# A new joint order of all engines' steps, nine landing places for loads, low parts last in the first layer tile, and constant matmuls ahead of TensorE's operands

**Profiler page.** How to read it: one execution, slowest core, us unless ns; L and a number is a source line. 1 busy time by engine, 2 the same in 40 slices (tenths; PEclk the granted TensorE clock), 3 DMA queues, 4 the chain that set the end, 5 groups by cost and what they waited for, 6 DMA issues and landing times.

```text
span 198.8 us, 2522 instructions
## 1 busy us (share of the span) xinstructions
PE 167.4 (84%) x932; PEld 140.9 (71%) x932; DVE 127.0 (64%) x233; ACT 57.8 (29%) x87; POOL 59.5 (30%) x89
## 2 busy tenths in 40 slices
PE   0038798974485999599999999999999999999993
PEld 0021343343384998495999699879987999999993
DVE  5594221789999988799556982796294278551221
ACT  2027614993420671750206001500340020020000
POOL 8365000079159055304600630071015006400000
PEclk9999999999979999999999999999999999999999
DMA  6996445942796694011001100110101011011011
GB/s 181 380 419 195 167 148 159 369 149 85 224 384 209 216 349 186 0 64 45 0 0 64 45 0 22 44 45 0 64 0 45 0 64 41 0 68 41 0 64 41
DMA packets 9611, 22.74 MB, mean 114 GB/s; under 512 B 1024, under 2 KB 5120, under 8 KB 9600
## 3 DMA queue, kind: packets, MB, share of 16 engines
q1 hardware_dynamic: 9456, 22.58, 32.0%
q10 hardware_dynamic: 144, 0.01, 0.0%
HBM read 18.39 MB, written 4.19 MB: 114 GB/s over the span
## 4 chain that ended last, share of the span: by engine, by line
PE 65%; DVE 18%; ACT 8%; issue 5%; POOL 2%; DMA 1%; DVEq 0%; POOLq 0%; ACTq 0%
PE bank_t L824 16%; PE bank_s L824 13%; PE bank_f L824 12%; PE bank_a L775 8%; DVE w_lo L585 3%; PE bank_x L812 3%; ACT w_hi L437 3%; PE bank_x L759 2%; PE bank_s L831 2%; PE bank_t L831 2%; ACT ctxq L424 2%; DVE stats L533 2%; DVE q L545 2%; PE bank_q L753 2%; DMA sc<-in_scalars 1%
## 5 line engine op out<-in xcount | busy, mean ns | idle before, releaser
L351 POOL TENSOR_TENSOR var<-mv,eps 128x1 f32<-128x1 f32 x8 | 1.5, 191 | 89.3 <-DVE mv L573 89.3
L775 PE MATMUL bank_a<-ctxq,qT 128*128 128x512 f16 x96 | 24.6, 400 | 1.2 <-ACT qT L406 1.2
L824 PE MATMUL bank_f<-w_hi,xT_lo 128*128 128x360 f32 x64 | 22.1, 345 | 3.8 <-DVE w_lo L585 3.8
L824 PE MATMUL bank_s<-w_hi,xT_lo 128*128 128x400 f32 x64 | 23.5, 367 | 1.4 <-DVE xs L558 1.4
L448 ACT ACTIVATE hwT_hi<-bank_f 128x128 fp32r<-128x128 f32 x8 | 2.2, 277 | 75.3 <-PE bank_f L846 75.3
L824 PE MATMUL bank_t<-w_hi,xT_lo 128*128 128x400 f32 x64 | 22.6, 354 | 0.0
L824 PE MATMUL bank_s<-w_hi,xT_hi 128*128 128x400 f32 x64 | 22.6, 353 | 0.0
L824 PE MATMUL bank_s<-w_lo,xT_hi 128*128 128x400 f32 x64 | 22.5, 352 | 0.0
L824 PE MATMUL bank_t<-w_hi,xT_hi 128*128 128x400 f32 x64 | 22.1, 345 | 0.0
L824 PE MATMUL bank_t<-w_lo,xT_hi 128*128 128x400 f32 x64 | 22.1, 345 | 0.0
L824 PE MATMUL bank_f<-w_hi,xT_hi 128*128 128x360 f32 x64 | 20.9, 327 | 0.0
(11 more groups left out here) (114 smaller groups left out, 348.9 us busy)
## 6 DMA issues: line engine op xcount, KB each, us to landing
ring<-in_ctx SPq DMA_DIRECT2D x16, 512.0 KB, 5.8
xs<-in_x SPq DMA_DIRECT2D x7, 512.0 KB, 6.3
out_y<-xs SPq DMA_DIRECT2D x8, 312.0 KB, 2.2
xs<-in_weights SPq DMA_DIRECT2D x4, 400.0 KB, 6.1
ring<-in_weights SPq DMA_DIRECT2D x4, 400.0 KB, 3.5
out_y<-xs SPq DMA_DIRECT2D x8, 200.0 KB, 1.9
ring<-in_weights SPq DMA_DIRECT2D x4, 360.0 KB, 3.4
xs<-in_x SPq DMA_DIRECT2D x2, 256.0 KB, 3.2
```

Source lines behind the costliest of these rows:

```text
L775: return pe.matmul(attn_bank(t, n)[:, :], qT[:, t % Q_SLOTS, k, :], ctxq[:, k, n * HALF:(n + 1) * HALF], start=(k == 0), stop=(k == KC - 1))
L824: ins = pe.matmul(lbank[g][:, 0:CUTS[g + 1] - CUTS[g]], l, r[:, k, cols], start=(k == 0 and a == 0), stop=(k == KC - 1 and a == 2))
```

**Old kernel.**

| What | Before |
|---|---|
| Time, median of 3 runs | 200.35 us (200.24 to 201.5) |
| Time of the profiled execution | 200.56 us |
| Its span | 198.8 us |
| TensorE matmuls, busy | 167.4 us (84%), 932 instructions |
| TensorE weight loads, busy | 140.9 us (71%) |
| VectorE, busy | 127.0 us (64%), 233 instructions |
| ScalarE, busy | 57.8 us (29%) |
| GpSimd, busy | 59.5 us (30%) |
| Moved by DMA | 22.74 MB |
| Chain that ended last | PE 65%, DVE 18%, ACT 8%, issue 5% |

**Computes.**

```python
# _layernorm(x) = (x - mean(x)) / sqrt(var(x) + 1e-5)
def fake_quant(x, s, z):                       # codes 0 to 255
    q = jnp.clip(jnp.round(x / s + z), 0, 255)
    return (q - z) * s
# x: (2, 512, 1024), ctx: (2, 1024, 1024)
x = x + tanh(g_xattn[0]) * matmul(fake_quant(_layernorm(x), s1, z1), fake_quant(ctx, s2, z2))
xn = _layernorm(x)
base = einsum('bsd,od->bso', xn, W_base) + b_base          # 1024 -> 1024
weights = sparsemax(einsum('bsd,ed->bse', xn, W_router) + b_router)   # 8 experts
h = einsum('bsd,edr->bser', xn, lora_A)                    # rank 16
x = x + tanh(g_ffn[0]) * (base + einsum('bser,bse,ero->bso', h, weights, lora_B))
```

**Modification.** Loads get nine landing places: the ring's five and those of x tiles 4 to 7. A table, `landing`, says what lands where and in which turn. SyncE, GpSimd, ScalarE, VectorE and TensorE get new lists, written out step by step, with finer steps: half tiles in `turn_x`, `xT_high`, `xT_low` and `add_attention`; `route` cut in three; the addition of the row and column terms apart from the moments. VectorE rounds two chunks of the first context in place of four and ScalarE six; the split of weights between VectorE and GpSimd changes by item. The scaling of the bias goes from VectorE to ScalarE, and the zeroing of buffers is shared out anew. A layer group is done in two passes: `layer_high` with the high weights, in halves, and then the low weights. For tile 0 the low pass goes by pairs of chunks (`first_tile_low`), after the high passes. In the steady part TensorE's list mixes groups of neighbouring tiles, attention and turns. Ahead of its first operand TensorE runs 90 matmuls on a constant tile (128 columns each, result unused).

Cut to the core; of the lists, their first part, with lines that were there before standing without a sign:

```diff
+SLOTS = 9
+WARMING = 90
+LAST_SUMS_AFTER = 3
...
-    ring_items = [("ctx", 0, k) for k in range(KC)]
-    ring_items += [("w", *i) for i in W1] + [("w", *W3[0]), ("w", *W3[1]), ("w", *W3[2]), ("lb", 0, 0), ("w", *W3[3])]
-    ring_items += [("ctx", 1, k) for k in range(KC)]
-    ROUNDED = {"V": [(0, 0), (0, 3), (0, 5), (0, 7)],
-               "S": [(0, 1), (0, 2), (0, 4), (0, 6)] + [(1, k) for k in range(KC)]}
-    LOWERED = {"V": W1 + [LB, W3[3]], "G": W2 + W3[:3]}
-    RAISED = W1 + W2 + [W3[0], LB] + W3[1:]
-    ZEROED_BY_V = 3
+    landing = [[("ctx", 0, 0), W1[1], LB, ("ctx", 1, 2), ("ctx", 1, 7)],
+               [("ctx", 0, 1), W1[2], W3[2], ("ctx", 1, 3)],
+               [("ctx", 0, 2), W1[3], W3[3], ("ctx", 1, 4)],
+               [("ctx", 0, 3), W2[0], ("ctx", 1, 0), ("ctx", 1, 5)],
+               [("ctx", 0, 4), W2[1], ("ctx", 1, 1), ("ctx", 1, 6)],
+               [("ctx", 0, 5), W2[2], ("x", TPB)],
+               [("ctx", 0, 6), W2[3], ("x", TPB + 1)],
+               [("ctx", 0, 7), W3[0], ("x", TPB + 2)],
+               [W1[0], W3[1], ("x", TPB + 3)]]
+    assert len(landing) == SLOTS
+    slot_of = {entry: (slot, turn) for slot, entries in enumerate(landing) for turn, entry in enumerate(entries)}
+    ROUNDED = {"V": [(0, 2), (0, 7)],
+               "S": [(0, 0), (0, 1), (0, 4), (0, 3), (0, 5), (0, 6), (1, 0), (1, 1), (1, 6), (1, 2), (1, 3),
+                    (1, 7), (1, 4), (1, 5)]}
+    LOWERED = {"V": [W1[3], W1[2], W2[0], W3[1], W3[0], W3[3]],
+               "G": [W1[0], W1[1], W2[2], W2[3], W2[1], LB, W3[2]]}
+    RAISED = [W1[0], W2[2], W2[1], W1[1], W1[2], W1[3], W3[1], W3[0], W2[0], W2[3], W3[2], W3[3], LB]
+    ZEROED = {"V": [1, 7, 4, 5], "G": [6, 3, 0, 2]}
...
         def attn_bank(t, n):
-            early = {(0, 0): "a0", (0, 1): "a1", (1, 0): "f", (1, 1): "s",
-                     (2, 0): "t", (2, 1): "a0", (3, 0): "a1", (3, 1): "s"}
-            return bank[early.get((t, n), f"a{n}")]
+            return bank[("s", "t")[n] if t == 1 else ("a0", "a1")[n]]
...
+        def slot_free(eng, entry):
+            slot, turn = slot_of[entry]
+            if turn:
+                last = landing[slot][turn - 1]
+                if last[0] == "ctx":
+                    ctx_is_rounded(eng, *last[1:])
+                else:
+                    low_ready(eng, last)
...
+            def land(entry, src):
+                slot, _ = slot_of[entry]
+                slot_free(sp, entry)
+                place = landing_place(entry) if entry[0] in ("ctx", "x") else raw_part(entry)
+                sp.dma_start(place, src).then_inc(landed[slot], 16)
...
+            load_ctx(0, 2)
+            load_first_x(0)
+            load_ctx(0, 0)
+            load_first_x(1)
+            load_x(1)
+            load_ctx(0, 1)
+            load_ctx(0, 4)
+            load_ctx(0, 3)
+            load_ctx(0, 5)
+            load_ctx(0, 6)
+            load_ctx(0, 7)
+            load_x(2)
+            load_w(W1[0])
+            load_x(3)
+            load_w(W2[2])
+            load_w(W2[1])
+            load_w(W3[0])
+            load_w(W1[1])
+            load_w(W1[3])
+            load_w(W3[1])
+            load_w(W1[2])
+            load_w(W2[0])
+            load_lora_b()
+            load_x(4)
+            load_w(W2[3])
+            load_w(W3[2])
...
+            zero_ctx(6)
+            zero_ctx(3)
+            zero_q(1)
+            zero_ctx(0)
+            zero_ctx(2)
+            zero_q(0)
+            q_scales(0)
+            q_scales(1)
+            q_scales(2)
+            low_part(W1[0])
             rsqrt2(0)
+            low_part(W1[1])
+            low_part(W2[2])
+            q_scales(3)
+            low_part(W2[3])
+            low_part(W2[1])
             rsqrt2(1)
...
+            round_ctx(0, 0)
+            round_ctx(0, 1)
             q_out(0)
+            round_ctx(0, 4)
+            round_ctx(0, 3)
+            round_ctx(0, 5)
+            round_ctx(0, 6)
+            q_out(1)
             sum_rows(0)
+            col_out(0, 0)
+            col_out(0, 1)
+            high_part(W1[0])
+            high_part(W2[2])
+            high_part(W2[1])
             sum_rows(1)
+            high_part(W1[1])
             q_out(2)
+            xT_high(0, 0)
+            xT_high(0, 1)
+            high_part(W1[2])
+            high_part(W1[3])
...
             tile_moments(0)
+            round_ctx(0, 2)
+            zero_ctx(5)
             quantise(0)
             tile_moments(1)
+            quantise(1)
+            round_ctx(0, 7)
             tile_moments(2)
+            add_attention(0, 0)
+            add_attention(0, 1)
+            add_terms(0)
+            norm_moments(0)
+            quantise(2)
+            normalise(0)
             tile_moments(3)
+            xT_low(0, 0)
+            add_attention(1, 0)
+            add_attention(1, 1)
+            low_part(W1[3])
+            xT_low(0, 1)
             quantise(3)
+            low_part(W1[2])
+            low_part(W2[0])
+            add_terms(1)
             norm_moments(1)
+            tile_moments(4)
+            add_attention(2, 0)
+            low_part(W3[1])
+            normalise(1)
+            low_part(W3[0])
+            route_sorted(0)
+            low_part(W3[3])
+            route_weights(0)
+            add_attention(2, 1)
+            weigh_experts(0)
+            xT_low(1, 0)
             hwT_low(0)
...
+            for _ in range(WARMING):
+                pe.matmul(bank["t"][:, 0:P], ones16[:, :], ones16[:, :], start=True, stop=True)
...
+            def bank_free(t, g):
+                if t >= 1:
+                    pe.wait_ge(layer_added, G * (t - 1) + {SECOND: 1, FIRST: 2, THIRD: 3}[g])
+                elif g == FIRST:
+                    pe.wait_ge(qT_ready, 2)
+                else:
+                    pe.wait_ge(attn_added, NH + {SECOND: 1, THIRD: 2}[g])
+            def layer_high(t, g, n):
+                cols, i = slice(CUTS[g], CUTS[g + 1]), t % 2
+                pe.wait_ge(xT_lo_done, NH * t + n + 1)
+                if n == 0:
+                    bank_free(t, g)
+                for k in range(4 * n, 4 * n + 4):
+                    if t == 0 and k % 2 == 0:
+                        high_ready(pe, (g, k // 2))
+                    for a, l in enumerate((xT_lo[:, i, k, :], xT_hi[:, i, k, :])):
+                        pe.matmul(lbank[g][:, 0:CUTS[g + 1] - CUTS[g]], l, w_hi[:, k, cols],
+                                  start=(k == 0 and a == 0), stop=False)
+            def low_pass(t, g, ks):
                 cols, i = slice(CUTS[g], CUTS[g + 1]), t % 2
                 for k in ks:
+                    ins = pe.matmul(lbank[g][:, 0:CUTS[g + 1] - CUTS[g]], xT_hi[:, i, k, :], w_lo[:, k, cols],
+                                    start=False, stop=(k == KC - 1))
+                if g == FIRST and KC - 1 in ks:
+                    ins.then_inc(first_done, 1)
+            def first_tile_low(g, kp):
+                low_ready(pe, (g, kp))
+                low_pass(0, g, range(2 * kp, 2 * kp + 2))
+            def layer_low(t, g):
+                low_pass(t, g, range(KC))
...
+            turn_q(0)
             sum_columns(0)
+            sum_columns(1)
+            sum_columns(2)
             attend_chunk(0, 0)
             attend_chunk(0, 1)
             attend_chunk(0, 2)
+            attend_chunk(0, 3)
+            sum_columns(3)
+            attend_chunk(0, 4)
+            sum_columns(4)
             turn_q(1)
+            attend_chunk(0, 5)
+            sum_columns(5)
+            attend_chunk(0, 6)
+            sum_columns(6)
+            attend_chunk(0, 7)
+            sum_columns(7)
+            attend_chunk(1, 0)
+            attend_chunk(1, 1)
+            attend_chunk(1, 2)
+            attend_chunk(1, 3)
+            attend_chunk(1, 4)
+            attend_chunk(1, 5)
+            attend_chunk(1, 6)
+            turn_q(2)
+            attend_chunk(1, 7)
+            turn_x(0, 0)
+            turn_x(0, 1)
             attend_half(2, 0)
+            layer_high(0, FIRST, 0)
             attend_half(2, 1)
+            layer_high(0, FIRST, 1)
+            layer_high(0, SECOND, 0)
+            turn_q(3)
+            layer_high(0, SECOND, 1)
+            first_tile_low(FIRST, 0)
+            first_tile_low(SECOND, 0)
+            first_tile_low(FIRST, 1)
+            layer_high(0, THIRD, 0)
+            first_tile_low(SECOND, 1)
+            first_tile_low(FIRST, 2)
+            first_tile_low(SECOND, 2)
+            first_tile_low(FIRST, 3)
+            first_tile_low(SECOND, 3)
+            turn_x(1, 0)
+            layer_high(0, THIRD, 1)
             attend_half(3, 0)
+            first_tile_low(THIRD, 0)
+            turn_hw(0)
             attend_half(3, 1)
+            experts(0, SECOND)
+            first_tile_low(THIRD, 1)
+            turn_x(1, 1)
+            first_tile_low(THIRD, 2)
+            experts(0, FIRST)
+            first_tile_low(THIRD, 3)
+            layer_high(1, SECOND, 0)
```

(268 more changed lines are left out.)

437 lines of the change are left out of this document (180 added, 257 removed).

**Effect.** Run time went down by 8.4%.

The changed kernel takes 183.82 us (median of 4, 182.5 to 184.33) against 200.3 us (200.1 to 201.5): a ratio of 0.916, 95% interval 0.910 to 0.921, 16.5 us faster. The profiled execution takes 183.34 us, its span is 181.6 us. Two of the 18 timed executions of the kernel before took about 197 us (196.8 and 197.13), and against these the gain is some 13 us.

The account below looks back on a forecast made before the run. The prediction took TensorE as the bound from 84.59 us to the end, with about 40 us lost before. Its sum was 200.35 - 5 (constant matmuls) - 16 (waits in the middle) = 179 us, range 171 to 190 us.

Parts of the forecast that it names:

- the first part: The first 84.6 us: TensorE has only some 45 us of work there, about 40 us are lost, and the change acts there.
- the dense part: From 84.59 us to the end: TensorE hardly pauses, is the bound, and does about 111 us of its some 156 us.
- VectorE's unbroken busy time in the middle: Middle of the kernel: twenty or so us of TensorE waits while VectorE is busy without a break.
- The middle term: Waits in the middle: 16 of the twenty us come back through less VectorE work, an earlier normalised tile and high passes.
- the first normalised tile stand behind roundings and four low parts: VectorE's list before the change: the first normalised tile waits behind these; the change ends that, within the 16 us.
- The term of 5 us for the constant matmuls: Before the first operand: they fill part of a 12 us wait and take most half-speed time away, about 5 us.
- The first operand still comes at about 10 us: Start of TensorE's work: the change does not move the first operand, still at about 10 us.
- That high passes need no low part: Middle of the kernel: TensorE has high passes to do meanwhile without low parts; counted within the 16 us.
- The feared long lists that bind each other: Strongest contrary case: one late load or GpSimd low part holds SyncE's loads, steady-part gaps eat the gain, 203 us; slower 0.07.

**Why the prediction was right in its outcome and wrong in two of its reasons.**

The forecast was 179 us in a range of 171 to 190; 183.8 us was measured. Its place was right: the gain lies in the first part, and the dense part gives nothing.

**The main cause, which the forecast did not see: VectorE and GpSimd no longer hold each other up.** The forecast took VectorE's unbroken busy time in the middle as work, and expected 16 us from a shorter list and a better order. The list was hardly shorter (VectorE 233 and 231 instructions; the two roundings and the scaling of the bias that left it had taken 2.3 us); its busy time fell from 127.0 to 111.5 us. In the kernel before, low parts of 0.9 us took 2.53 us beside GpSimd's, and normalisings of 0.81 us took up to 2.87 us beside GpSimd's addition of the bias. On the chain that sets the end this came to about 13.4 us: 4.9 in three low parts, 1.7 in the experts' weights, 1.4 in LoRA B's low part, 1.4 and 2.0 in two normalisings, 2.0 in a quantising. Narrowing GpSimd's long instructions to eight columns, with the old kernel's lists in their old order, took the time from 200.4 to 188.4 us: 12.0 us, where the whole change brings 16.5. Four unused GpSimd instructions put back into the new kernel cost 7 us (190.8 us). They made the routed rows, on which tile 0's expert matmuls wait, 6.6 us later; 4.7 us of that are stretched instructions of VectorE, and 1.9 us stand ahead of them, where GpSimd's own low parts had come later. One wait that kept two stretches of low parts apart in the old kernel took three of them from 7.60 to 2.54 us and the median from 201.7 to 197.75 us; one of seven runs of the old kernel beside it took 196.8 us, so the size of this last gain is not certain.

The Trainium skill, "SBUF — State Buffer", section "SBUF: two separate sides", says that VectorE and GpSimd share a pair of ports, which an instruction of VectorE takes in a two-port mode, or with two inputs in SBUF when GpSimd's reads SBUF too; whoever starts first has the pair for the whole instruction, and the other is blocked. The traces agree for the low parts, which have two inputs in SBUF (0.90 us alone, 2.53 us beside GpSimd's), and for the normalisings (0.81 and 2.87 us); which port it is no run here shows.

**The middle term, 16 us, was too large by three.** TensorE's idle time from the first operand to the end fell from 19.6 to 6.5 us, 13.1 us. Of its reasons one was misread: the forecast has the first normalised tile stand behind roundings and four low parts, but in the kernel before that tile was normalised at 40.37 us and the first low part came behind it, at 41.09 us. The new lists do bring it to 29.12 us, 11 us earlier. What this lead is worth no run isolates; with GpSimd narrowed the old kernel gained its 12.0 us without it, the tile being normalised at 40.90 us there.

**The term of 5 us for the constant matmuls was wrong in its mechanism.** TensorE's busy time, without the constant matmuls, did fall by 4.8 us; but with them left out the new kernel takes 183.0 us, against 183.8 us with them. They end at 8.5 us, the first operand comes at 12.6 us, and in between the granted clock falls to a half, 1.2 GHz. It reads 0.50 up to 18.6 us and, behind a wait of 1.94 us for a quantising, again from about 29 to 32 us. In the kernel before, with waits between TensorE's first matmuls, a pair of column sums still takes 1.03 us at 18.6 us and about half of that from 27 us on, and from 54 to 57 us the granted clock reads 0.50 once more. An estimate, half of TensorE's busy time in these stretches: half speed cost TensorE some 7 us before and some 5 us now, so it is a part of the 4.8 us only. Nor does the time follow it: with the constant matmuls left out TensorE is busy for another 2.4 us less (160.2 us), and the span falls by 0.7 us (180.9 us). What the closer succession of TensorE's matmuls is worth in time, no run isolates.

**"The first operand still comes at about 10 us" was 2.6 us too early.** It is a turn of q at 12.58 us, which waits 4.04 us for VectorE's quantising; the first operand before was at 11.85 us. With +0.7 us here, -13.1 and -4.8, the span falls by 17.2 us; the forecast had -21. That the forecast came within 5 us of the time is in part luck: 16 us were laid to a list that was hardly shorter, and 5 us to matmuls that are worth nothing.

**That high passes need no low part** was counted on as part of the middle term. With the low weights right behind the high ones the new kernel took 185.2 us in the median, and two of its four runs were as fast as the new kernel (182.3 and 183.7 us): little worth, and not settled. **The feared long lists that bind each other** did not eat the gain, though the chain shows them: GpSimd's low parts hold a load of weights (33.77 us, 4.91 us long), and GpSimd's next low parts (39.67 us) wait for what it brings. TensorE has work meanwhile, and waits for VectorE's routed rows of tile 0 once, 1.4 us; these were still the last to come, as the forecast had it. The nine landing places, which the forecast gave no price, have none: with five the new kernel took 183.7 us.

If the gains add, some 4.5 of the 16.5 us are not given by the collisions in the kernel before. The lists of the front part, with the earlier first tile, are the candidate; this stays open.

**What to carry to other kernels.**

A busy time is not yet work: divide it by the number of instructions and compare with the shortest of the same shape. Where one instruction of VectorE takes two or three times the shortest, look at what GpSimd does at that moment, and move one of the two, even by a wait. An order in which one signal lets both go on makes them meet again and again: in the kernel before GpSimd gave VectorE the root for a normalising and went straight on to an addition of the bias, and four of the eight normalisings took 2.56 to 2.87 us beside one. Constant matmuls that end 4 us ahead of TensorE's first operand were worth nothing here; what they give when they reach up to it, no run shows.

**What the runs showed of the hardware.**

A collision is about as long as GpSimd's instruction, not as VectorE's: the experts' weights on 8 columns took 1.94 and 2.16 us instead of 0.23 us, beside low parts of GpSimd of some 2.2 and 2.35 us. GpSimd loses too: its four low parts of 800 columns took 9.40 us beside VectorE's, and two took 3.81 us in the new kernel, 1.9 us each. Moments of rows in SBUF were not held up: they took 0.68 us each in all kernels, two of them within an addition of the bias (62.05 to 63.29 us in the new kernel). In the kernel without the constant matmuls the granted clock reads 1.00 from 10 us on, while eight turns of 128 columns take 1.01 us there and 0.45 us later; before a trace's first change of the clock, compare durations and do not go by that column.
